# A two-layer expert kernel on one core: whole last products of the second layer, halves only in the third product, and 28 short zero products in front

## The chip, the cores and the metric

One core of a Trainium2 chip. The metric is the device time of one execution of the kernel, in microseconds (us).

## What is computed

```python
def _L0_cond_ref(x, indices, W1, b1, W2, b2, We, be):
    h = jax.nn.gelu(jnp.einsum('bni,ih->bnh', x, W1) + b1, approximate=False)
    shared_x = jnp.einsum('bnh,ho->bno', h, W2) + b2
    expert_x = jnp.einsum('bnh,bhp->bnp', h, We[indices]) + be[indices][:, None, :]
    return jnp.concatenate([shared_x, expert_x], axis=-1)

def _L1_cond_ref(x, subject_id, weight, bias):
    return jnp.einsum('bnh,boh->bno', x, weight[subject_id]) + bias[subject_id][:, None, :]

x = x + _L0_cond_ref(x, idx, W1, b1, W2, b2, We, be)
x = x + _L1_cond_ref(x, idx, L1_weight, L1_bias)
```

x is (2, 1024, 256) in float32, the hidden width is 1024, and each of the two batch entries picks one of eight experts.

## The kernel before

The 2048 tokens are cut into NT = 4 tiles of TOK = 512 tokens. Tokens lie along the free dimension, features on the 128 partitions, so 256 features are two row blocks (k on the input side, c on the output side) and the 1024 hidden features are NJ = 8 blocks (j). Three products run per tile: product A (x by W1, into the banks a_ps, 32 steps s = 8t + j), product B (the gelu output h by the second layer's weights v, into y_ps[0] and y_ps[1]) and product C (x1 = x + y + bias, by the layer L1's weights l1, into z_ps[0] and z_ps[1]). The identity is added to l1, so that product C holds the second residual too.

Each float32 operand is split into a rounded part (hi) and a rest (lo), and each product is three matmuls: weights lo by hi, weights hi by hi, weights hi by lo. ScalarE (ACT) makes the hi parts, VectorE (DVE) the lo parts. Product B runs LAG = 4 steps behind product A. Every engine's order is written out by hand; semaphores release one engine to another.

At the end, after the last product A, four steps of product B are left, for both row blocks, then product C of tile 3:

- lines 712 to 715: row block c = 0 of product B, four steps of three matmuls of 512 columns (`product_b`, L633 to L635); then row block c = 1 in two halves of 256 columns (`product_b_last`, L697 to L699), all twelve matmuls of the first half, then the twelve of the second half into the spare bank `y_last` = a_ps[2], which releases DVE after each half.
- `residual_x1` (L441) forms x1_full of c = 0 on DVE, `residual_x1_last` (L524, L526, L533) that of c = 1, ACT rounds it into x1_hi (L325), DVE subtracts it into x1_lo (L447, L529, L536). All go in halves for the last tile.
- `product_c_last` (L680, L681, L684) goes half by half of the columns: in each half both k, in each k both c. The second half uses the banks a_ps[0] and a_ps[1].
- The output of c = 0 is made by ACT (L377), a half at a time, and sent from ACT's own queue (L380); that of c = 1 is made by DVE (L458), a half at a time, and sent from SP (L267). Four transfers of 128 KB each.

In front of everything `warm_up` (L552 to L556) multiplies zeros: WARM = 12 matmuls of 128 columns, two of 512 columns into z_ps[0], and one of 512 columns into each of a_ps[0] and a_ps[1], which opens these two banks for the half-wise first steps (L566).

Of the kernel before, what the change touches and what calls it, by code (L numbers as in the profile page):

```python
# [27 lines left out]
P = 128  # L28
TOK = 512
# [4 lines left out]
WARM = 12  # L34
# [23 lines left out]
def columns(t, NT):  # L58
    return [slice(0, TOK)] if t < NT - 1 else [slice(0, HALF), slice(HALF, TOK)]


def out_pieces(NT, OC):
    return [(t, c, cols) for t in range(NT) for c in range(OC) for cols in columns(t, NT)]


def two_layer_kernel(nc, xw, idx, b1, expert_w, expert_b, out):
# [34 lines left out]
    with ExitStack() as ctx:  # L101
# [36 lines left out]
        y_last = a_ps[2]  # L138

        def z_bank(c, n):  # L140

            return z_ps[c] if n == 0 else a_ps[c]

# [4 lines left out]
        def x1_count(t, c, n):  # L148

            return OC * t + c * len(columns(t, NT)) + n + 1  # L150

        def out_count(t, c, n):

            return OC * t + n * OC + c + 1
# [28 lines left out]
        y_last_done = sem("y_last_done")  # L183
        x1_most = sem("x1_most")
# [15 lines left out]
        def out_part(t, c, n):  # L200
            cols = columns(t, NT)[n]
            return stretch(out, (t * OC + c) * TOK + cols.start, cols.stop - cols.start)
# [4 lines left out]
        def _(sp):  # L207
# [49 lines left out]
            for t in range(NT):  # L257
                for n, cols in enumerate(columns(t, NT)):
                    if t < NT - 1:
                        for c in range(OC):  # L260
                            sp.wait_ge(o_ready, out_count(t, c, n))
                            sp.dma_start(out_part(t, c, n), o_sb[:, t % 2, c, cols]).then_inc(stored[t % 2], 16)
                    else:

                        c = OC - 1
                        sp.wait_ge(o_ready, OC * t + n + 1)
                        sp.dma_start(out_part(t, c, n), o_sb[:, t % 2, c, cols]).then_inc(stored[t % 2], 16)  # L267
            for n in range(2):
                sp.wait_ge(stored[n], 16 * OC * sum(len(columns(t, NT)) for t in range(n, NT, 2)))
# [21 lines left out]
        def _(act):  # L291
# [28 lines left out]
            def split_x1_hi(t, c):  # L320
                for n, cols in enumerate(columns(t, NT)):
# [51 lines left out]
            def last_out(n, cols):  # L373

                t, c = NT - 1, 0
                act.wait_ge(z_done, out_count(t, c, n))
                nc.scalar.activation(o_sb[:, t % 2, c, cols], z_bank(c, n)[:, cols], ACT.Identity,  # L377
                                     bias=eb_col[:, t // TPB, OC + c:OC + c + 1]).then_inc(o_last_ready, 1)
                act.wait_ge(o_last_ready, n + 1)
                act.dma_start(out_part(t, c, n), o_sb[:, t % 2, c, cols]).then_inc(stored[t % 2], 16)  # L380

            act.wait_ge(eb_in[B - 1], 16)
            act.wait_ge(stored[(NT - 1) % 2], 16 * OC * ((NT - 1) // 2))
            for n, cols in enumerate(columns(NT - 1, NT)):
                last_out(n, cols)

        @block.vector
        def _(dve):
# [42 lines left out]
            def residual_x1(t, c):  # L431
# [8 lines left out]
                for cols in columns(t, NT):  # L440
# [3 lines left out]
            def split_x1_lo(t, c):  # L444
                for n, cols in enumerate(columns(t, NT)):
# [5 lines left out]
            def residual_out(t):  # L451
# [3 lines left out]
                for n, cols in enumerate(columns(t, NT)):  # L455
                    for c in range(0 if t < NT - 1 else OC - 1, OC):
                        dve.wait_ge(z_done, out_count(t, c, n))
                        nc.vector.tensor_scalar(o_sb[:, t % 2, c, cols], z_bank(c, n)[:, cols],  # L458
                                                eb_col[:, b, OC + c:OC + c + 1], None,
                                                ALU.add).then_inc(o_ready, 1)  # L460
# [56 lines left out]
            def residual_x1_last():  # L517


                t, c = NT - 1, OC - 1  # L520
                first, second = columns(t, NT)
                bias = eb_col[:, t // TPB, c:c + 1]
                dve.wait_ge(y_last_done, 1)
                nc.vector.scalar_tensor_tensor(x1_full[:, t % 2, c, first], y_ps[c][:, first], bias,  # L524
                                               x_raw[:, t, c, first], ALU.add, ALU.add).then_inc(x1_ready, 1)
                nc.vector.scalar_tensor_tensor(x1_full[:, t % 2, c, second], y_ps[c][:, second], bias,  # L526
                                               x_raw[:, t, c, second], ALU.add, ALU.add).then_inc(x1_most, 1)
                dve.wait_ge(x1_hi_ready, x1_count(t, c, 0))
                nc.vector.tensor_tensor(x1_lo[:, t % 2, c, first], x1_full[:, t % 2, c, first],  # L529
                                        x1_hi[:, t % 2, c, first].bitcast(F32), ALU.subtract).then_inc(x1_lo_ready, 1)  # L530
                dve.wait_ge(y_last_done, 2)
                dve.wait_ge(x1_most, 1)
                nc.vector.tensor_tensor(x1_full[:, t % 2, c, second], y_last[:, second],  # L533
                                        x1_full[:, t % 2, c, second], ALU.add).then_inc(x1_ready, 1)
                dve.wait_ge(x1_hi_ready, x1_count(t, c, 1))
                nc.vector.tensor_tensor(x1_lo[:, t % 2, c, second], x1_full[:, t % 2, c, second],  # L536
                                        x1_hi[:, t % 2, c, second].bitcast(F32), ALU.subtract).then_inc(x1_lo_ready, 1)
# [8 lines left out]
        def _(pe):  # L546
            def warm_up():
# [94 lines left out]
            def product_c(t):  # L642
# [7 lines left out]
                for k in range(KI):  # L650
                    hi, lo = x1_hi[:, t % 2, k], x1_lo[:, t % 2, k]
                    pe.wait_ge(x1_hi_ready, x1_count(t, k, 0))
                    for c in range(OC):
                        if k == 0 and t >= 1:
                            pe.wait_ge(o_ready, OC * (t - 1) + c + 1)
# [11 lines left out]
            def product_c_last():  # L667
# [4 lines left out]
                for n, cols in enumerate(columns(t, NT)):  # L672
                    for k in range(KI):
                        hi, lo = x1_hi[:, t % 2, k, cols], x1_lo[:, t % 2, k, cols]
                        pe.wait_ge(x1_hi_ready, x1_count(t, k, n))
                        for c in range(OC):
                            if k == 0 and n == 0:
                                pe.wait_ge(o_ready, OC * (t - 1) + c + 1)
                            z, out_cols = z_bank(c, n)[:, cols], slice(c * P, (c + 1) * P)
                            nc.tensor.matmul(z, l1_lo[:, b, k, out_cols], hi, start=(k == 0), stop=False)  # L680
                            nc.tensor.matmul(z, l1_hi[:, b, k, out_cols], hi, start=False, stop=False)  # L681
                            if c == 0:
# [84 lines left out]
```

## Time and profile before

| | us |
|---|---|
| median of 3 runs | 107.29 (107.23 to 107.8) |
| the profiled execution, its own time | 107.21 |
| its span, from first to last instruction | 105.4 |
| TensorE busy | 101.9 (97%) |
| ScalarE busy | 59.0 (56%) |
| VectorE busy | 54.8 (52%) |
| DMA moved | 7.17 MB |

The profile is one execution. Its own time is 1.8 us above the span, and 0.08 us below the median. In its chain of work that ended last each step is followed back to what released it. Starts and durations in the timeline are from the start of the span. A matmul's duration reaches beyond the start of the next one, since they are pipelined: the distance from start to start is what a matmul costs in a stream. A timeline row with xN holds N instructions, from the first one's start to the last one's end.

### The profile page before, as it was taken

Reading aid. Unit: us, or ns where it says so; the run is one execution under the profiler, and the core shown is the slowest. Engines: PE = TensorE matmul, PEld = TensorE weight load, DVE = VectorE, ACT = ScalarE, POOL = GpSimd, SP = SyncE. Lnnn points to the kernel's source line nnn. Section 1 sums busy time; section 2 is a strip of 40 time slices with the busy share of each in tenths; the row PEclk is TensorE's granted clock in tenths of the full one; section 3 lists DMA queues with packets and bytes.
Section 4 is the critical chain, followed back from the end, with each engine's and each line's share of the span. In section 5 each row is a group of like instructions: output and inputs, shape, how many; then the busy total and the mean of one; then the engine's idle time right before and its main releaser. Section 6 shows DMA issues by size and latency. Waiting matters only on the chain.

```text
span 105.4 us, 1322 instructions
## 1 busy us (share of the span) xinstructions
PE 101.9 (97%) x478; PEld 84.4 (80%) x478; DVE 54.8 (52%) x99; ACT 59.0 (56%) x104; POOL 1.4 (1%) x7
## 2 busy tenths in 40 slices
PE   6999999999999999999999999999999999999990
PEld 5578888888888888888888888888888888888980
DVE  0768788754499670272229560254226820227941
ACT  5349998996689643444449470444448540440450
POOL 5000000000000000000000000000000000000000
PEclk9999999999999999999999999999999999999999
DMA  2989899000000000005000000004000000004114
GB/s 77 261 233 306 260 385 375 2 0 0 0 0 3 3 0 0 6 0 199 0 0 0 0 0 0 0 6 166 33 0 0 0 0 0 0 0 163 42 51 148
DMA packets 5192, 7.17 MB, mean 68 GB/s; under 512 B 834, under 2 KB 3138, under 8 KB 5186
## 3 DMA queue, kind: packets, MB, share of 16 engines
q1 hardware_dynamic: 4864, 6.82, 19.6%
q10 hardware_dynamic: 290, 0.26, 0.7%
q8 instruction: 4, 0.07, 0.3%
q0 software_dynamic: 32, 0.00, 0.1%
q14 instruction: 2, 0.02, 0.0%
HBM read 4.99 MB, written 2.10 MB: 67 GB/s over the span
## 4 chain that ended last, share of the span: by engine, by line
PE 97%; DVE 0%; issue 0%
PE y_ps L634 13%; PE y_ps L635 13%; PE y_ps L633 13%; PE a_ps L618 12%; PE a_ps L615 12%; PE a_ps L612 12%; PE z_ps L662 3%; PE z_ps L658 3%; PE z_ps L657 3%; PE a_ps L566 2%; PE a_ps L596 1%; PE z_ps L552 1%; PE a_ps L594 1%; PE a_ps L591 1%; PE z_ps L554 1%; PE a_ps L556 1%
## 5 line engine op out<-in xcount | busy, mean ns | idle before, releaser
L428 DVE TENSOR_TENSOR h_lo<-h_full,h_hi 128x512 fp32r<-128x512 f32 x32 | 22.1, 690 | 38.4 <-ACT h_full L317 38.2
L316 ACT ACTIVATE h_hi<-a_ps,b_col 128x512 fp32r<-128x512 f32 x32 | 22.1, 689 | 32.6 <-PE a_ps L618 31.9
L634 PE MATMUL y_ps<-h_hi,v_hi 128*128 128x512 f32 x60 | 23.4, 389 | 0.0
L633 PE MATMUL y_ps<-h_hi,v_lo 128*128 128x512 f32 x60 | 23.4, 389 | 0.0
L635 PE MATMUL y_ps<-h_lo,v_hi 128*128 128x512 f32 x60 | 23.3, 389 | 0.0
L317 ACT ACTIVATE h_full<-a_ps,b_col 128x512 f32<-128x512 f32 x32 | 21.9, 685 | 0.0
L618 PE MATMUL a_ps<-x_hi,w_lo 128*128 128x512 f32 x56 | 21.8, 389 | 0.0
L612 PE MATMUL a_ps<-x_hi,w_hi 128*128 128x512 f32 x56 | 21.8, 389 | 0.0
L615 PE MATMUL a_ps<-x_lo,w_hi 128*128 128x512 f32 x56 | 21.8, 389 | 0.0
L633 PEld LDWEIGHTS y_ps<-h_hi,v_lo 128*128 128x128 f32 x60 | 11.3, 188 | 2.4
L634 PEld LDWEIGHTS y_ps<-h_hi,v_hi 128*128 128x128 f32 x60 | 11.3, 188 | 2.3
L635 PEld LDWEIGHTS y_ps<-h_lo,v_hi 128*128 128x128 f32 x60 | 11.3, 188 | 2.3
L615 PEld LDWEIGHTS a_ps<-x_lo,w_hi 128*128 128x128 f32 x56 | 10.5, 188 | 2.2
L612 PEld LDWEIGHTS a_ps<-x_hi,w_hi 128*128 128x128 f32 x56 | 10.5, 188 | 2.2
L618 PEld LDWEIGHTS a_ps<-x_hi,w_lo 128*128 128x128 f32 x56 | 10.5, 188 | 2.1
L325 ACT ACTIVATE x_hi<-x_full 128x512 fp32r<-128x512 f32 (+1 forms) x10 | 5.5, 548 | 5.8 <-DVE x_full L441 3.9
L441 DVE SCALAR_TENSOR_TENSOR x_full<-y_ps,eb_col,x_raw 128x512 f32<-128x512 f32 (+1 forms) x8 | 5.2, 683 | 3.7 <-PE y_ps L635 3.6
L458 DVE TENSOR_SCALAR o_sb<-z_ps,eb_col 128x512 f32<-128x512 f32 (+1 forms) x7 | 4.7, 707 | 0.1
L447 DVE TENSOR_TENSOR x_lo<-x_full,x_hi 128x512 fp32r<-128x512 f32 (+1 forms) x8 | 4.7, 619 | 0.1
L657 PE MATMUL z_ps<-x_hi,l_lo 128*128 128x512 f32 x12 | 4.7, 389 | 0.0
L658 PE MATMUL z_ps<-x_hi,l_hi 128*128 128x512 f32 x12 | 4.7, 389 | 0.0
L391 DVE TENSOR_TENSOR x_lo<-x_raw,x_hi 128x512 fp32r<-128x512 f32 x7 | 4.6, 685 | 0.2 <-ACT x_hi L337 0.2
(81 smaller groups left out, 87.0 us busy)
## 6 DMA issues: line engine op xcount, KB each, us to landing
x_raw<-xw SPq DMA_DIRECT2D x7, 256.0 KB, 4.9
out<-o_sb SPq DMA_DIRECT2D x6, 256.0 KB, 2.1
ex_raw<-expert_w SPq DMA_DIRECT2D x2, 384.0 KB, 4.9
w_raw<-xw SPq DMA_DIRECT2D x4, 128.0 KB, 2.7
w_raw<-xw SPq DMA_DIRECT2D x2, 256.0 KB, 4.2
w_raw<-xw SPq DMA_DIRECT2D x2, 192.0 KB, 4.1
w_raw<-xw SPq DMA_DIRECT2D x1, 384.0 KB, 4.3
x_raw<-xw SPq DMA_DIRECT2D x2, 128.0 KB, 2.2
```

The lines of the kernel that those rows point to most:

```text
L316: nc.scalar.activation(h_hi[:, s % H_SLOTS], a_ps[s % A_BANKS][:], ACT.Gelu, bias=b1_col[:, j:j + 1])
L317: nc.scalar.activation(h_full[:, s % H_SLOTS], a_ps[s % A_BANKS][:], ACT.Gelu, bias=b1_col[:, j:j + 1]).then_inc(gelu_done, 1)
L325: nc.scalar.activation(x1_hi[:, t % 2, c, cols], x1_full[:, t % 2, c, cols], ACT.Copy).then_inc(x1_hi_ready, 1)
L428: nc.vector.tensor_tensor(h_lo[:, n], h_full[:, n], h_hi[:, n].bitcast(F32), ALU.subtract).then_inc(h_ready, 1)
L612: nc.tensor.matmul(bank[:], w1_hi[:, k, j], x_hi[:, t, k], start=(k == 0), stop=False)
L615: nc.tensor.matmul(bank[:], w1_hi[:, k, j], x_lo[:, t, k], start=False, stop=False)
L618: last = nc.tensor.matmul(bank[:], w1_lo[:, k, j], x_hi[:, t, k], start=False, stop=(k == KI - 1))
L633: nc.tensor.matmul(y_ps[c][:], v_lo[:, b, j, out_cols], h_hi[:, n], start=(j == 0), stop=False)
L634: nc.tensor.matmul(y_ps[c][:], v_hi[:, b, j, out_cols], h_hi[:, n], start=False, stop=False)
L635: last = nc.tensor.matmul(y_ps[c][:], v_hi[:, b, j, out_cols], h_lo[:, n], start=False, stop=(j == NJ - 1))
L657: nc.tensor.matmul(z_ps[c][:], l1_lo[:, b, k, out_cols], hi, start=(k == 0), stop=False)
L658: nc.tensor.matmul(z_ps[c][:], l1_hi[:, b, k, out_cols], hi, start=False, stop=False)
```

## The change

The number of zero matmuls in front of 128 columns goes from 12 to 20, the two of 512 columns go away, and each of the two 512-column ones that open a_ps[0] and a_ps[1] becomes four of 128 columns: 28 short ones in all.

At the end, product B of row block c = 1 is no longer in halves: `product_b_last`, the spare bank and `residual_x1_last` go away, and both row blocks are twelve matmuls of 512 columns. x1 of c = 0 is formed, rounded and split whole, that of c = 1 in halves. Product C of tile 3 has a new order: first k = 0 (row block 0 whole, row block 1 in halves), then k = 1 in halves, arranged so that what needs the second half's lo part comes late, row block 0 is finished first, then the first half of row block 1, then its second half. The output of row block 0 becomes one whole tile made by ACT and sent by SP (256 KB); the first half of row block 1 is made by DVE and sent by SP, the second half is made by ACT and sent from ACT's queue (128 KB each).

```diff
-WARM = 12
+WARM = 20
...
-def columns(t, NT):
-    return [slice(0, TOK)] if t < NT - 1 else [slice(0, HALF), slice(HALF, TOK)]
+def columns(t, c, NT, OC):
+
+    return [slice(0, TOK)] if t * OC + c < NT * OC - 1 else [slice(0, HALF), slice(HALF, TOK)]
...
         def z_bank(c, n):
 
-            return z_ps[c] if n == 0 else a_ps[c]
...
+            return z_ps[c] if n == 0 else a_ps[0]
...
+            t, c = NT - 1, OC - 1
+            sp.wait_ge(o_last_ready, c)
+            sp.dma_start(out_part(t, 0, 0), o_sb[:, t % 2, 0]).then_inc(stored[t % 2], 16)
+            sp.wait_ge(o_ready, OC * t + 1)
+            sp.dma_start(out_part(t, c, 0), o_sb[:, t % 2, c, 0:HALF]).then_inc(stored[t % 2], 16)
...
-            for n, cols in enumerate(columns(NT - 1, NT)):
-                last_out(n, cols)
+            for c, n, cols in [(0, 0, slice(0, TOK)), (OC - 1, 1, slice(HALF, TOK))]:
+                act.wait_ge(z_done, z_count(t, c, n))
                 nc.scalar.activation(o_sb[:, t % 2, c, cols], z_bank(c, n)[:, cols], ACT.Identity,
                                      bias=eb_col[:, t // TPB, OC + c:OC + c + 1]).then_inc(o_last_ready, 1)
...
+            act.wait_ge(o_last_ready, OC)
+            act.dma_start(out_part(t, c, n), o_sb[:, t % 2, c, cols]).then_inc(stored[t % 2], 16)
...
-            for c in range(OC - 1):
+            for c in range(OC):
                 residual_x1(NT - 1, c)
                 split_x1_lo(NT - 1, c)
-            residual_x1_last()
             residual_out(NT - 1)
...
-                for _ in range(2):
-                    nc.tensor.matmul(z_ps[0][:], zeros[:, 0:P], zeros, start=True, stop=True)
                 for j in range(2):
-                    nc.tensor.matmul(a_ps[j][:], zeros[:, 0:P], zeros, start=True, stop=False)
+                    for n in range(0, TOK, P):
+                        nc.tensor.matmul(a_ps[j][:, n:n + P], zeros[:, 0:P], zeros[:, 0:P], start=(n == 0), stop=False)
...
+                for c in range(OC):
+                    if c == 0:
+                        pe.wait_ge(x1_hi_ready, x1_count(t, 0, 0))
+                    pe.wait_ge(o_ready, z_count(t - 1, c, 0))
+                    for n, cols in enumerate(columns(t, c, NT, OC)):
+                        product(c, n, l1_lo, 0, x1_hi, cols, start=True)
+                        product(c, n, l1_hi, 0, x1_hi, cols)
+                        if c == 0:
+                            pe.wait_ge(x1_lo_ready, x1_count(t, 0, 0))
+                        product(c, n, l1_hi, 0, x1_lo, cols)
+                for n, cols in enumerate((first, second)):
+                    pe.wait_ge(x1_hi_ready, x1_count(t, 1, n))
+                    product(0, 0, l1_lo, 1, x1_hi, cols)
+                    product(0, 0, l1_hi, 1, x1_hi, cols)
+                pe.wait_ge(x1_lo_ready, x1_count(t, 1, 0))
+                product(0, 0, l1_hi, 1, x1_lo, first)
+                product(1, 0, l1_lo, 1, x1_hi, first)
+                pe.wait_ge(x1_lo_ready, x1_count(t, 1, 1))
+                product(0, 0, l1_hi, 1, x1_lo, second, stop=True).then_inc(z_done, 1)
+                product(1, 0, l1_hi, 1, x1_hi, first)
+                product(1, 0, l1_hi, 1, x1_lo, first, stop=True).then_inc(z_done, 1)
+                product(1, 1, l1_lo, 1, x1_hi, second)
+                product(1, 1, l1_hi, 1, x1_hi, second)
+                product(1, 1, l1_hi, 1, x1_lo, second, stop=True).then_inc(z_done, 1)
...
-            for s in range(STEPS - LAG, STEPS):
-                product_b(s, range(OC - 1))
-            for n in range(len(columns(NT - 1, NT))):
-                product_b_last(n)
+            for c in range(OC):
+                for s in range(STEPS - LAG, STEPS):
+                    product_b(s, [c])
             product_c(NT - 1)
```

## Rows read from the trace of the kernel before

**Rows 1.** The page's busy times, and its chain of work that ended last, by engine.
```profile
PE 101.9 (97%) x478; PEld 84.4 (80%) x478; DVE 54.8 (52%) x99; ACT 59.0 (56%) x104; POOL 1.4 (1%) x7
...
PE 97%; DVE 0%; issue 0%
```

**Rows 2.** Timeline of the tail, TensorE: whole ones, first half, first and last of product C.
```profile
94.06 0.39 PE L633 MATMUL y_ps<-h_hi,v_lo 128*128 128x512 f32 x1
...
96.55 0.39 PE L635 MATMUL y_ps<-h_lo,v_hi 128*128 128x512 f32 x1
...
96.78 0.28 PE L697 MATMUL y_ps<-h_hi,v_lo 128*128 128x256 f32 x1
...
99.65 0.28 PE L680 MATMUL z_ps<-x_hi,l_lo 128*128 128x256 f32 x1
...
102.41 0.28 PE L684 MATMUL a_ps<-x_lo,l_hi 128*128 128x256 f32 x1
```

**Rows 3.** Timeline of the tail: the steps from a matmul to DVE and to ACT.
```profile
96.98 0.88 DVE L441 SCALAR_TENSOR_TENSOR x_full<-y_ps,eb_col,x_raw 128x256 f32<-128x256 f32 x2 [0.77 <-PE y_ps L635]
...
97.50 0.81 ACT L325 ACTIVATE x_hi<-x_full 128x256 fp32r<-128x256 f32 x2 [3.33 <-DVE x_full L441]
...
97.95 0.81 DVE L447 TENSOR_TENSOR x_lo<-x_full,x_hi 128x256 fp32r<-128x256 f32 x2
...
102.05 0.28 PE L684 MATMUL a_ps<-x_lo,l_hi 128*128 128x256 f32 x1
...
102.37 0.47 ACT L377 ACTIVATE o_sb<-a_ps,eb_col 128x256 f32<-128x256 f32 x1 [0.88 <-PE a_ps L684]
...
102.73 0.48 DVE L458 TENSOR_SCALAR o_sb<-a_ps,eb_col 128x256 f32<-128x256 f32 x1 [0.88 <-PE a_ps L684]
```

**Rows 4.** Timeline of the tail: the issues of the last tile's four outputs.
```profile
101.52 0.38 ACTq L380 DMA_DIRECT2D out<-o_sb  x1
...
101.88 1.70 SPq L267 DMA_DIRECT2D out<-o_sb  x2
...
102.88 0.34 ACTq L380 DMA_DIRECT2D out<-o_sb  x1
```

**Rows 5.** Stretches: length, busy time per engine, then TensorE clock, DMA share, GB/s.
```profile
0.79:2.03 1.24, 1.24 (x13) 1.24 (x13) 0.06 (x1) 0.72 (x1) 0.79 (x2) 1.00 0.16 54
...
96.40:97.80 1.40, 1.40 (x12) 1.32 (x11) 0.82 (x2) 0.30 (x1) 0.00 (x0) 1.00 0.99 370
...
103.30:103.70 0.40, 0.00 (x0) 0.00 (x0) 0.00 (x0) 0.00 (x0) 0.00 (x0) 1.00 0.00 0
103.70:104.60 0.90, 0.00 (x0) 0.00 (x0) 0.00 (x0) 0.00 (x0) 0.00 (x0) 1.00 0.87 291
104.60:105.40 0.80, 0.00 (x0) 0.00 (x0) 0.00 (x0) 0.00 (x0) 0.00 (x0) 1.00 0.00 0
```

**Rows 6.** Timeline of the head: start, duration, engine, line, operation, idle before.
```profile
0.79 1.44 PE L552 MATMUL z_ps<-const-float32-0.0 128*128 128x128 bf16 x12 [0.79 <-PEq L751]
...
2.03 1.06 PE L554 MATMUL z_ps<-const-float32-0.0 128*128 128x512 bf16 x2
...
2.88 1.04 PE L556 MATMUL a_ps<-const-float32-0.0 128*128 128x512 bf16 x2
2.88 0.15 PEld L556 LDWEIGHTS a_ps<-const-float32-0.0 128*128 128x128 bf16 x1 [0.28 <-issue]
...
3.34 0.29 DVE L465 CAST x_hi<-x_raw 128x256 fp32r<-128x256 f32 x1 [0.24 <-DMA x_raw<-xw]
3.67 0.43 DVE L467 TENSOR_TENSOR x_lo<-x_raw,x_hi 128x256 fp32r<-128x256 f32 x1
...
3.78 0.47 PE L566 MATMUL a_ps<-x_hi,w_hi 128*128 128x256 f32 x2
...
4.15 0.51 PE L566 MATMUL a_ps<-x_lo,w_hi 128*128 128x256 f32 x2
```

**Rows 7.** The page's costliest groups: ACT reading a bank whole, mean ns of one.
```profile
L317 ACT ACTIVATE h_full<-a_ps,b_col 128x512 f32<-128x512 f32 x32 | 21.9, 685 | 0.0
```

More of the change, by code:

```diff
@@ L439, in residual_x1 @@
                     dve.wait_ge(eb_in[b], 16)
-                for cols in columns(t, NT):
+                for cols in columns(t, c, NT, OC):
                     nc.vector.scalar_tensor_tensor(x1_full[:, t % 2, c, cols], y_ps[c][:, cols], eb_col[:, b, c:c + 1],
@@ L444, in split_x1_lo @@
             def split_x1_lo(t, c):
-                for n, cols in enumerate(columns(t, NT)):
+                for n, cols in enumerate(columns(t, c, NT, OC)):
                     dve.wait_ge(x1_hi_ready, x1_count(t, c, n))
@@ L454, in residual_out @@
                     dve.wait_ge(stored[t % 2], 16 * OC * (t // 2))
[L455 to L460, printed above, removed]
+                for c in range(0 if t < NT - 1 else OC - 1, OC):
+                    cols = columns(t, c, NT, OC)[0]
+                    dve.wait_ge(z_done, z_count(t, c, 0))
+                    nc.vector.tensor_scalar(o_sb[:, t % 2, c, cols], z_ps[c][:, cols],
+                                            eb_col[:, b, OC + c:OC + c + 1], None, ALU.add).then_inc(o_ready, 1)
             nc.vector.memset(warm_act[:], 0.0).then_inc(warm_set, 1)
@@ L671, in product_c_last @@
                 b = t // TPB
[L672 to L682, printed above, removed]
-                                pe.wait_ge(x1_lo_ready, x1_count(t, k, n))
-                            last = nc.tensor.matmul(z, l1_hi[:, b, k, out_cols], lo, start=False, stop=(k == KI - 1))
-                            if k == KI - 1:
-                                last.then_inc(z_done, 1)
@@ L688, in product_b_last @@
-            def product_b_last(n):
-                c, b, cols = OC - 1, (NT - 1) // TPB, columns(NT - 1, NT)[n]
-                out_cols = slice(c * P, (c + 1) * P)
-                bank = y_ps[c] if n == 0 else y_last
-                for s in range(STEPS - LAG, STEPS):
-                    j, m = s % NJ, s % H_SLOTS
-                    new, end = n == 1 and s == STEPS - LAG, s == STEPS - 1
-                    nc.tensor.matmul(bank[:, cols], v_lo[:, b, j, out_cols], h_hi[:, m, cols], start=new, stop=False)
-                    nc.tensor.matmul(bank[:, cols], v_hi[:, b, j, out_cols], h_hi[:, m, cols], start=False, stop=False)
-                    last = nc.tensor.matmul(bank[:, cols], v_hi[:, b, j, out_cols], h_lo[:, m, cols],
-                                            start=False, stop=end)
-                last.then_inc(y_last_done, 1)
+                first, second = columns(t, OC - 1, NT, OC)
@@ new lines, in product @@
+                def product(c, n, w, k, x, cols, start=False, stop=False):
+                    return nc.tensor.matmul(z_bank(c, n)[:, cols], w[:, b, k, c * P:(c + 1) * P], x[:, t % 2, k, cols],
+                                            start=start, stop=stop)
+                for c in range(OC):
+                    if c == 0:
+                        pe.wait_ge(x1_hi_ready, x1_count(t, 0, 0))
+                    pe.wait_ge(o_ready, z_count(t - 1, c, 0))
+                    for n, cols in enumerate(columns(t, c, NT, OC)):
+                        product(c, n, l1_lo, 0, x1_hi, cols, start=True)
[3 more added lines that the diff above has]
+                        product(c, n, l1_hi, 0, x1_lo, cols)
@@ L710, in _ @@
                     product_b(s - LAG, range(OC))
[L712 to L715 removed]
+            for c in range(OC):
+                for s in range(STEPS - LAG, STEPS):
+                    product_b(s, [c])
             product_c(NT - 1)
```

62 lines of the change are left out of this document (13 added, 49 removed).

## The prediction, made before the changed kernel was run

> **What bounds the kernel now.** I read the page first, for what the chain of work that ended last is made of: TensorE holds 97% of it, and the other engines are busy for about half of the span [rows 1]. So in the middle only matmul time counts, and the change touches nothing there. Two places are left: the head, where TensorE waits for its first data, and the tail, where the work passes from TensorE to ScalarE (ACT) and VectorE (DVE) and then to the DMA queues. For both I read the timeline, which shows who starts after whom, and for the end the stretches, whose DMA share and rate show when bytes move.
>
> The reader is to see this in the tail. The last matmul starts at 102.41 [rows 2], DVE takes it up at 102.73 and is done at 102.73 + 0.48 = 103.21 [rows 3]; SP issues the last transfer, whose issue ends at 101.88 + 1.70 = 103.58 and so began at about 103.24, and ACT's queue issued its last one at 102.88 [rows 4]. No byte moves from 103.30 to 103.70, then 0.90 us carry the 256 KB of both transfers at 87% share, and from 104.60 nothing moves until the span ends at 105.40 [rows 5]. So the end is: issue, 0.85 us until the first bytes (102.88 to about 103.73), one block of two transfers that lie close behind each other, and about 0.8 us of landing and closing. The first two of the four outputs, issued at 101.52 and 101.88 [rows 4], are out before that block begins.
>
> **The head.** It keeps its columns: before 12 x 128 + 4 x 512 = 3584, after 28 x 128 = 3584. The twelve short ones take (2.03 - 0.79) / 12 = 0.103 us each, the long ones (2.88 - 2.03) / 2 = 0.425 us and (3.78 - 2.88) / 2 = 0.45 us with the handover [rows 6]. Sixteen short ones in place of four long ones cost 16 x 0.103 = 1.65 us against 1.75 us, between 0 and 0.1 us less. A gain there would be cut off: the first real matmul, at 3.78, needs x_hi, which DVE finishes at 3.34 + 0.29 = 3.63, and the next pair needs x_lo, done at 3.67 + 0.43 = 4.10, and starts at 4.15 [rows 6]. I take no gain. A loss is possible if the sequence of 28 loads and products doesn't keep the pace; the nearest row for it is the zeros' weight load of 0.15 us [rows 6]. At that pace sixteen cost 16 x 0.15 = 2.40 us, 0.65 more, of which about 0.15 is covered by the wait for x_lo (two matmuls of 0.12 from 3.78 are done at 4.02, the pair behind starts at 4.15). The ends are -0.1 and +0.5; I take 0, since twelve such pairs in a row kept 0.103.
>
> The pace of the zeros is that of the lower of the two clock levels, since 512 columns in 0.425 us are 1.2 GHz, although the granted clock of that stretch is written as 1.00 [rows 5, 6]. The Trainium skill says, on the page "TensorE: Matmul & The Clock Gate" (section "Wait — 56ns, not 53.3ns?"), that a cold matmul costs its columns at 1.2 GHz and nothing fixed: 106.7 ns against 426.7 ns for four times the columns, so a change of 0. The same section says that with hardware decode off a matmul costs the sequencer some 62 ns; an estimate from that page's figure, with load and product both paying it, is 0.124 us a pair, 16 x 0.017 = 0.27 us more in the head. The twelve rows at 0.103 speak against the second and for the first.
>
> **Product B at the end.** The twelve whole matmuls before the first half one take 96.78 - 94.06 = 2.72 us, 0.227 each [rows 2]. The 24 half ones of row block 1 take 99.65 - 96.78 = 2.87 us, 0.12 each [rows 2]. Twelve whole ones take 2.72 us: 0.15 us less. Product C would start at 96.78 + 2.72 = 99.50 in place of 99.65. These are matmuls on the chain, so the 0.15 is real on TensorE. The page named above (section "Back-to-back issue gap") gives 2.5 ns as the fixed part of a warm matmul; by it, twelve matmuls fewer would give 0.03 us. The trace has 0.12 against 0.227 / 2 = 0.113, 0.007 more for each half, and so 24 x 0.007 = 0.16 for the twelve pairs, and the trace is used.
>
> **Product C.** Before, 24 halves, (102.41 - 99.65) / 23 = 0.12 each, 2.88 us. After, 3 whole and 18 halves: 3 x 0.227 + 18 x 0.12 = 2.84 us, 0.04 less. Now the waits. What hid x1 of row block 1 before was that its first half was formed beside the second half of product B. After, all of it waits for the last matmul of product B, which starts at 99.50 - 0.23 = 99.27:
> - DVE takes up a whole matmul 96.98 - 96.55 = 0.43 after its start [rows 2, 3]: first half 99.70; the second 0.40 later (two in 0.88, one 0.48), 100.10.
> - ACT starts 97.50 - 96.98 = 0.52 behind DVE [rows 3]: 100.22 and 100.62.
> - DVE's lo part starts 97.95 - 97.50 = 0.45 behind ACT [rows 3]: 100.67 and 101.07. One half takes 0.42 there (two in 0.81, 0.39 apart).
> - TensorE's weight load starts 0.05 after the producer's end (4.10 to 4.15 [rows 6]) and leads its matmul by 0.12 in the stream. So hi of the first half lets a matmul start at 100.22 + 0.42 + 0.05 + 0.12 = 100.81, hi of the second at 101.21, lo of the first at 101.26, lo of the second at 101.66.
>
> TensorE wants them in this order. The nine matmuls of k = 0 end their issue at 99.50 + 0.68 + 6 x 0.12 = 100.90: the first half is there (100.81). The second half's hi is wanted at 101.14 and there at 101.21: a stall of 0.07. The first half's lo is wanted at 101.45, there; the second half's at 101.69, there at 101.66. The cover is thus nine matmuls, 1.40 us, and is almost used up; anything that makes this ladder longer by d costs d. I take 0.07, with 0 and 0.25 as ends. So the third lo matmul of row block 0 starts at 99.50 + 0.68 + 12 x 0.12 + 0.07 = 101.69, the last of the first half of row block 1 at 101.93, the very last at 102.29, against 102.41 before. TensorE gains 0.12 (-0.15 - 0.04 + 0.07).
>
> The other edits have a cover. x1 of row block 0 whole starts at 96.98 and needs about 0.7 + 0.7 + 0.7, until 99.1, before DVE is wanted at 99.70 and TensorE at 99.50 wants the hi part, done at about 98.4. The waits on the previous tile's outputs, and on its stores, are long met: tile 2's outputs move from 96.40 to 97.80 [rows 5].
>
> **The outputs.** ACT takes up a half 102.37 - 102.05 = 0.32 after its matmul starts [rows 3], a whole bank takes 0.69 [rows 7]. Row block 0: 101.69 + 0.32 = 102.01, done 102.70, SP issues at 102.73, its first bytes 0.85 later, 103.58. Row block 1, first half: DVE from 101.93 + 0.32 = 102.25 to 102.73; SP is issuing then, so its second issue is at about 103.1, bytes from 103.95. SP thus has one transfer queued behind the whole one. Second half: 102.29 + 0.32 = 102.61, and ACT is free by then (one ACTIVATE behind another starts 0.1 before the first ends: 102.6); done at 102.61 + 0.47 = 103.08, ACT's queue issues at 103.12, bytes from 103.97. The last issue comes 0.12 earlier than before (103.12 against 103.24).
>
> But how many bytes are still to move? 256 KB + 128 KB + 128 KB, all in one block, where before 256 KB stood in it. Two 256 KB transfers took 0.99 x 1.40 = 1.39 us, 0.69 each; two of 128 KB took 0.87 x 0.90 = 0.78 us, 0.39 each [rows 5]. The DMA engines were all busy in the former. The block becomes 0.69 + 0.78 = 1.47 us, and it starts at 103.58 in place of 103.73. It has no hole: the others arrive at 103.95 to 103.97, before the whole one is through at 104.27. It ends at 105.05, where the same reading of before gives 103.73 + 0.78 = 104.51. That is +0.54 us, = +0.69 for the whole tile in the block, -0.15 for its earlier start. The landing behind it stays.
>
> The Trainium skill, page "DMA: Bandwidth & Descriptors", section "Rules for kernel authors", advises to merge small transfers into one large one. The stretches [rows 5] show what merging gives here: 0.69 in place of 0.78 for the same bytes, 0.09 us of engine time. By the rule the outputs would be cheaper after the change, not dearer; the result that this would give stands with the first rival.
>
> **Sum.** Head 0; TensorE's last matmul 0.12 earlier, which no longer sets the end; DMA block +0.54. Profiled execution: 107.21 + 0.54 = 107.75 us. The profiled one lies 0.08 below the median; both kernels would have that, and I leave it to the range.
>
> **Rivals.**
> 1. *The transfers don't share a limit* (faster side). If the three transfers ran beside each other, the last issue would set the end, and it comes 0.12 earlier: 107.09. For it: the whole tile is issued 0.4 before the others. Against it: share 0.99 at 370 GB/s with just two transfers in flight, and 291 GB/s at share 0.87 with transfers of two different queues [rows 5]. It would decide if the whole tile were issued 0.69 before the others, at 102.4, where it is 102.73. Chance 0.10. The skill's rule on merging, named above, comes out on this side too.
> 2. *The short zeros don't keep pace.* Price +0.5 on the head, with 107.75 it gives 108.25. It needs pairs at 0.15 in place of 0.103. Chance 0.08. The estimate from the skill's 62 ns, in the head's part, lies on this side.
> 3. *The ladder DVE, ACT, DVE, TensorE is longer than read*, and TensorE stalls by 0.25 in place of 0.07: the block starts 0.18 later, 107.93. Half instructions of two engines in a chain leave no slack. Chance 0.17.
> 4. *The block is cheaper than the sum of its parts.* TensorE's stall is 0 (0.07 earlier), and the two halves join the whole one without the gaps that their own 0.78 for 256 KB has: at 370 GB/s throughout the 512 KB take 1.42 in place of 1.47, and a first issue at 102.5 is not out of reach if ACT hands over sooner than the 0.32 read from a half. Together about 0.3 less: 107.45. Against it: the nearest rows give none of the three alone more than 0.1. Chance 0.12.
>
> The forecast, 107.6 to 107.9, has 0.53. The range is 107.2 to 108.15: it holds the forecast, rivals 3 and 4, and leaves out rival 1 and most of rival 2, 0.17. A change of 0.5%, 0.54 us, is about what a measurement of this kernel can tell from none, and the forecast against the median of 107.29 is +0.46, or +0.54 against its own execution; so it lies on the bound itself. Faster by over 0.5% needs 106.75, which none of the cases gives: 0.03. Slower by over 0.5%: rivals 2 and 3 and four tenths of the forecast, 0.08 + 0.17 + 0.22 = 0.47, of which I take 0.46. Within 0.5%: the rest, 0.51.
>
> **What would show it.** In the profile after: twelve whole matmuls for row block 1 of product B in 2.72 us; a gap on TensorE of about 0.07 in the k = 1 part of product C; ACT's whole output of 0.69 us; SP's issue at about 102.7; a DMA stretch of 1.4 to 1.5 us at full share, without a hole, in place of 0.9. In the head: the first real matmul at 3.78 and its second pair at 4.15, as before. The prediction is wrong if the first real matmul moves by more than 0.1, if the last stretch of DMA is not longer by about 0.6, or if the last bytes end before 104.7.

## The result, and the profile after

The changed kernel takes 1.0068 times the time of the kernel before, with a 95% interval of 1.0043 to 1.0093: slower by 0.73 us, between 0.46 and 1.0. The medians are 108.32 us (107.61 to 108.87, 8 runs) and 107.41 us (107.23 to 107.8, 8 runs); they lie 0.91 us apart, inside that interval. The profiled execution took 108.50 us with a span of 106.6 us, where the one before had 107.21 and 105.4 (its busy times are in [rows 1]). The two profiled executions lie 1.29 us apart, more than the medians.

The page after: busy times, and the chain by engine.

```profile
PE 102.4 (96%) x475; PEld 85.8 (80%) x475; DVE 53.8 (50%) x95; ACT 58.8 (55%) x103; POOL 1.4 (1%) x7
...
PE 95%; ACT 1%; issue 0%; ACTq 0%
```

TensorE still holds nearly the whole chain, so the page alone doesn't say where 1.2 us of span came from. The timeline does, if it is cut at one point that both kernels have: the start of the first of the last matmuls of product B on row block 1. In the kernel before, it is at 96.78 [rows 2]. In the changed kernel's timeline of TensorE it is at 97.41:

```profile
97.41 0.39 PE L602 MATMUL y_ps<-h_hi,v_lo 128*128 128x512 f32 x1
...
100.13 0.39 PE L644 MATMUL z_ps<-x_hi,l_lo 128*128 128x512 f32 x1
...
101.65 0.28 PE L644 MATMUL z_ps<-x_hi,l_hi 128*128 128x256 f32 x1
...
101.76 0.34 PE L644 MATMUL z_ps<-x_hi,l_lo 128*128 128x256 f32 x1
...
101.94 0.28 PE L644 MATMUL z_ps<-x_hi,l_hi 128*128 128x256 f32 x1
...
102.29 0.28 PE L644 MATMUL z_ps<-x_lo,l_hi 128*128 128x256 f32 x1
...
102.88 0.28 PE L644 MATMUL a_ps<-x_lo,l_hi 128*128 128x256 f32 x1
```

So 0.63 us were lost before this point and the rest behind it. Call this point the cut, and what follows it the tail. With one more digit, the tail is 105.44 - 96.78 = 8.66 us before and 106.65 - 97.41 = 9.23 us after, +0.57.

**The tail.** Row block 1 of product B takes 100.13 - 97.41 = 2.72 us against 2.87 [rows 2]. The one stall on TensorE is at 101.76: the next matmul starts 0.18 later in place of 0.12. The last matmul starts 102.88 - 97.41 = 5.47 behind the cut, where it was 102.41 - 96.78 = 5.63 [rows 2]: TensorE gained 0.16. What it released, in the timeline of all engines:

```profile
102.68 0.69 ACT L376 ACTIVATE o_sb<-z_ps,eb_col 128x512 f32<-128x512 f32 x1 [1.02 <-PE z_ps L644]
...
102.91 0.48 DVE L452 TENSOR_SCALAR o_sb<-z_ps,eb_col 128x256 f32<-128x256 f32 x1 [0.79 <-PE z_ps L644]
103.27 0.47 ACT L376 ACTIVATE o_sb<-a_ps,eb_col 128x256 f32<-128x256 f32 x1
103.39 0.33 SPq L262 DMA_DIRECT2D out<-o_sb  x1
103.77 0.39 ACTq L379 DMA_DIRECT2D out<-o_sb  x1
103.77 0.43 SPq L264 DMA_DIRECT2D out<-o_sb  x1
```

Three transfers are issued within 0.4 us, the whole tile first. The last issue is at 103.77 - 97.41 = 6.36; before, it was at 103.24 - 96.78 = 6.46 [rows 4, 2]. And yet the end came later. The stretches show why (length, busy time per engine, clock, DMA share, GB/s; they answer to the last three lines of [rows 5]):

```profile
103.50:104.20 0.70, 0.00 (x0) 0.00 (x0) 0.00 (x0) 0.24 (x1) 0.00 (x0) 1.00 0.00 0
104.20:105.80 1.60, 0.00 (x0) 0.00 (x0) 0.00 (x0) 0.00 (x0) 0.00 (x0) 1.00 0.95 328
105.80:106.60 0.80, 0.00 (x0) 0.00 (x0) 0.00 (x0) 0.00 (x0) 0.00 (x0) 1.00 0.00 0
```

One stretch of 1.6 us at share 0.95 carries 512 KB, where 0.90 us carried 256 KB. The closing 0.8 us are the same. Before, the first two of the four transfers had moved in a stretch of their own:

```profile
102.20:103.30 1.10, 0.49 (x5) 0.28 (x3) 0.48 (x1) 0.47 (x1) 0.00 (x0) 1.00 0.70 238
```

At 238 GB/s these are the 256 KB of two transfers, and nothing moved from 103.30 to 103.70 [rows 5], so these bytes did not hold up the last two transfers.

**The head.** The 28 short zeros end where the 16 did, and the first real matmul starts at 3.79, as before [rows 6]. Behind it the two traces part:

```profile
2.88 1.06 PE L525 MATMUL a_ps<-const-float32-0.0 128*128 128x128 bf16 x8
...
3.79 0.77 PE L535 MATMUL a_ps<-x_hi,w_hi 128*128 128x256 f32 x2
...
4.36 0.63 PE L535 MATMUL a_ps<-x_lo,w_hi 128*128 128x256 f32 x2
...
4.78 0.65 PE L535 MATMUL a_ps<-x_hi,w_hi 128*128 128x256 f32 x2
...
5.23 0.98 PE L535 MATMUL a_ps<-x_hi,w_lo 128*128 128x256 f32 x4
...
6.05 0.40 PE L535 MATMUL a_ps<-x_lo,w_hi 128*128 128x256 f32 x2
...
6.29 0.40 PE L560 MATMUL a_ps<-x_hi,w_hi 128*128 128x512 f32 x1
```

The four at 5.23 are (6.05 - 5.23) / 4 = 0.205 us apart, the lower of TensorE's two levels (256 columns at 1.2 GHz are 0.213), and only those from 6.05 on are 0.12 apart, near 0.107 for 2.4 GHz. In the trace of before the same four, at 4.74, already had the 0.12 pace. The first matmul of 512 columns starts at 6.29 where it started at 5.46, as these rows of the kernel before show:

```profile
4.74 0.64 PE L566 MATMUL a_ps<-x_hi,w_lo 128*128 128x256 f32 x4
5.22 0.40 PE L566 MATMUL a_ps<-x_lo,w_hi 128*128 128x256 f32 x2
5.46 0.40 PE L591 MATMUL a_ps<-x_hi,w_hi 128*128 128x512 f32 x1
```

Of these 0.83 us, 0.63 are left at the cut. The granted clock is written as 1.00 throughout in both, so in the head the pace of the matmuls shows the level better than that column. The experiments had to tell whether the short zeros put off this rise.

### The profile page after: what moved, and what is told of

It reads as the page before. It is cut to its first block, busy times and chain, and to the rows that moved or that the text cites. A ratio compares the mean times of both kernels' runs of the same rounds, so it can differ in the third digit from the quotient of the medians.

```text
span 106.6 us, 1308 instructions
## 1 busy us (share of the span) xinstructions
PE 102.4 (96%) x475; PEld 85.8 (80%) x475; DVE 53.8 (50%) x95; ACT 58.8 (55%) x103; POOL 1.4 (1%) x7
## 4 chain that ended last, share of the span: by engine, by line
PE 95%; ACT 1%; issue 0%; ACTq 0%
PE y_ps L604 14%; PE y_ps L602 14%; PE y_ps L603 14%; PE a_ps L587 12%; PE a_ps L581 12%; PE a_ps L584 12%; PE z_ps L626 3%; PE z_ps L631 3%; PE z_ps L627 3%; PE a_ps L535 2%; PE z_ps L522 2%; PE z_ps L644 2%; PE a_ps L560 1%; PE a_ps L565 1%; PE a_ps L563 1%; ACT o_sb L376 1%
## 5 line engine op out<-in xcount | busy, mean ns | idle before, releaser
L602 PE MATMUL y_ps<-h_hi,v_lo 128*128 128x512 f32 x64 | 24.9, 389 | 0.0
L603 PE MATMUL y_ps<-h_hi,v_hi 128*128 128x512 f32 x64 | 24.9, 389 | 0.0
L604 PE MATMUL y_ps<-h_lo,v_hi 128*128 128x512 f32 x64 | 24.9, 389 | 0.0
L604 PEld LDWEIGHTS y_ps<-h_lo,v_hi 128*128 128x128 f32 x64 | 12.0, 188 | 2.5
L603 PEld LDWEIGHTS y_ps<-h_hi,v_hi 128*128 128x128 f32 x64 | 12.0, 188 | 2.5
L602 PEld LDWEIGHTS y_ps<-h_hi,v_lo 128*128 128x128 f32 x64 | 12.0, 188 | 2.4
L435 DVE SCALAR_TENSOR_TENSOR x_full<-y_ps,eb_col,x_raw 128x512 f32<-128x512 f32 (+1 forms) x9 | 5.9, 691 | 4.2 <-PE y_ps L604 4.2
L441 DVE TENSOR_TENSOR x_lo<-x_full,x_hi 128x512 fp32r<-128x512 f32 (+1 forms) x9 | 5.4, 628 | 0.8 <-ACT x_hi L322 0.7
```

What stands on the lines that cost most here:

```text
L435: nc.vector.scalar_tensor_tensor(x1_full[:, t % 2, c, cols], y_ps[c][:, cols], eb_col[:, b, c:c + 1], x_raw[:, t, c, cols], ALU.add, ALU.a ...
L602: nc.tensor.matmul(y_ps[c][:], v_lo[:, b, j, out_cols], h_hi[:, n], start=(j == 0), stop=False)
L603: nc.tensor.matmul(y_ps[c][:], v_hi[:, b, j, out_cols], h_hi[:, n], start=False, stop=False)
L604: last = nc.tensor.matmul(y_ps[c][:], v_hi[:, b, j, out_cols], h_lo[:, n], start=False, stop=(j == NJ - 1))
```

## The experiments

The cut and the tail are used throughout. The tail hardly varies (8.65 to 8.66 us in four kernels with the tail of before, 9.23 and 9.24 in two with the changed one), while whole times of one kernel scatter over 0.6 to 1.3 us, so a difference of 0.1 us can be read from the tail and not from the times. The heads differ in the zeros alone: before, e1, e3, g1, g4 and g5 have the zeros of before, and after, e2 and g2 the 28 short ones.

| kernel | first 512-column matmul | cut | last matmul behind the cut | tail | ratio (95%) |
|---|---|---|---|---|---|
| before | 5.46 | 96.78 | 5.63 | 8.66 | 1 |
| after | 6.29 | 97.41 | 5.47 | 9.23 | 1.0068 (1.0043 to 1.0093) |
| e1, tail only | 6.52 | 97.78 | 5.47 | 9.24 | 1.0044 (1.0018 to 1.0070) |
| e2, zeros only | 6.31 | 97.47 | 5.63 | 8.66 | 1.0014 (0.9987 to 1.0041) |
| e3, half bytes | 6.02 | 97.17 | 5.48 | 8.98 | 1.0029 (1.0001 to 1.0056) |
| e4, long zeros | 5.72 | 97.14 | 5.63 | 8.65 | 0.9993 (0.9970 to 1.0017) |
| g1, four outputs | 5.87 | 97.01 | 5.47 | 8.93 | 1.0063 (1.0030 to 1.0096) |
| g2, no whole one | 6.46 | 97.62 | 5.48 | 8.62 | one execution |
| g4, cut at 320 | 5.68 | 97.20 | 6.06 | 8.90 | 1.0029 (1.0007 to 1.0051) |
| g5, last step | 6.03 | 97.31 | 5.75 | 8.79 | 0.9985 (0.9963 to 1.0006) |
| h1, 56 zeros | 5.84 | 96.99 | 5.63 | 8.66 | 0.9999 (0.9976 to 1.0023) |

### Each half of the change alone

e1 is the changed kernel with the old zeros:

```diff
-WARM = 20
+WARM = 12
...
+                for _ in range(2):
+                    nc.tensor.matmul(z_ps[0][:], zeros[:, 0:P], zeros, start=True, stop=True)
                 for j in range(2):
-                    for n in range(0, TOK, P):
-                        nc.tensor.matmul(a_ps[j][:, n:n + P], zeros[:, 0:P], zeros[:, 0:P], start=(n == 0), stop=False)
+                    nc.tensor.matmul(a_ps[j][:], zeros[:, 0:P], zeros, start=True, stop=False)
```

> The changed kernel with the zeros of the kernel before (12 short and 4 long ones). Theory A, that the tail alone costs what the sum said: +0.47 to +0.57 us against before (ratio 1.0045 to 1.005), and in the profile the stretch from the first of the last twelve matmuls of product B, row block 1, to the end is 9.2 us against 8.62 before. Theory B, that the transfers share no limit: -0.1 us. Theory C, that the tail costs the whole measured difference: +0.7 us and more.

The tail is 9.24 us and the ratio 1.0044, +0.47 us (0.19 to 0.75). Theory A holds; B falls, since its -0.1 us lies outside the interval. C isn't excluded by the ratio alone, but by the tail: it grew by 0.58 us and no more.

e2 is the kernel before with the 28 short zeros, the same edit the other way round.

> The kernel before with the 28 short zeros of the change and nothing else. Theory D, that the short zeros put off the rise of TensorE's clock level: the halves of the first steps are paced 0.2 us until about 6 us as in the profile of the changed kernel, and the time is +0.3 to +0.7 us. Theory E, that the late rise in that profile was the chance of one execution: within 0.1 us of before, with the rise early in some profiles and late in others whatever the zeros.

Its tail is that of before, to 0.01 us. The rise is late here too: the four matmuls at 5.49 begin slow and end fast.

```profile
4.90 0.80 PE L565 MATMUL a_ps<-x_hi,w_hi 128*128 128x256 f32 x2
5.49 0.74 PE L565 MATMUL a_ps<-x_hi,w_lo 128*128 128x256 f32 x4
6.07 0.40 PE L565 MATMUL a_ps<-x_lo,w_hi 128*128 128x256 f32 x2
```

Yet the time is +0.15 us with an interval of -0.14 to +0.44, which leaves out most of theory D's +0.3 to +0.7, but not all of it. And e1, with the old zeros, has the latest rise of all: its last pair of halves is still 0.21 apart at 6.09, and the first 512-column matmul starts at 6.52.

```profile
5.24 1.05 PE L536 MATMUL a_ps<-x_hi,w_lo 128*128 128x256 f32 x4
6.09 0.63 PE L536 MATMUL a_ps<-x_lo,w_hi 128*128 128x256 f32 x2
6.52 0.49 PE L561 MATMUL a_ps<-x_hi,w_hi 128*128 128x512 f32 x1
6.85 0.39 PE L564 MATMUL a_ps<-x_lo,w_hi 128*128 128x512 f32 x1
```

So a late rise can come without short zeros. Whether they add to it was tried at both ends of their length, on the kernel before.

```diff
-                for _ in range(WARM):
-                    nc.tensor.matmul(z_ps[0][:, 0:P], zeros[:, 0:P], zeros[:, 0:P], start=True, stop=True)
-                for _ in range(2):
+                for _ in range(5):
                     nc.tensor.matmul(z_ps[0][:], zeros[:, 0:P], zeros, start=True, stop=True)
```

> The kernel before with all zeros long: five of 512 columns into the z bank in place of twelve of 128 and two of 512, then the two that open the a banks; 3584 columns as before. Theory D: not slower than before, 0 to 0.3 us less, since there are fewer and longer ones. Theory E: within 0.1 us of before.

e4: 0.9993, which both theories allow. The other end, h1, is e2 with every zero matmul cut in two, 40 of 64 columns into the z bank and 16 into the a banks:

```diff
-                for _ in range(WARM):
-                    nc.tensor.matmul(z_ps[0][:, 0:P], zeros[:, 0:P], zeros[:, 0:P], start=True, stop=True)
...
+                for _ in range(2 * WARM):
+                    nc.tensor.matmul(z_ps[0][:, 0:P // 2], zeros[:, 0:P], zeros[:, 0:P // 2], start=True, stop=True)
...
+                    for n in range(0, TOK, P // 2):
+                        nc.tensor.matmul(a_ps[j][:, n:n + P // 2], zeros[:, 0:P], zeros[:, 0:P // 2], start=(n == 0),
+                                         stop=False)
```

> The kernel before with 56 zeros of 64 columns in front in place of its 12 and 4: again 3584 columns, cut twice as fine as in the change. The e2 run left between -0.1% and +0.4% for 28 of 128 columns. Theory D, that shorter zeros cost because of their number or put off the rise of the clock level: clearly over e2, +0.5 us and more against before, with the first real matmul later than 3.9 us or the rise later than 6 us. If the cost is the pace alone, 56 weight loads at 0.11 us put the first real matmul at 0.8 + 56 x 0.11 = 7.0 us, +3 us. Theory E: first real matmul at 3.8 us, a rise anywhere from 3.8 to 6.7 us as in the ten traces so far, and the time within 0.3 us of before.

h1: 0.9999 (0.9976 to 1.0023), and even 56 pairs of a load and a product keep the pace of their columns. The zeros span (2.90 - 0.80) / 40 = 0.053 us each, and the first real matmul starts at 3.78:

```profile
0.80 2.29 PE L552 MATMUL z_ps<-const-float32-0.0 128*128 128x64 bf16 x40 [0.80 <-PEq L751]
2.90 1.04 PE L555 MATMUL a_ps<-const-float32-0.0 128*128 128x64 bf16 x16
3.78 0.77 PE L566 MATMUL a_ps<-x_hi,w_hi 128*128 128x256 f32 x2
4.35 0.63 PE L566 MATMUL a_ps<-x_lo,w_hi 128*128 128x256 f32 x2
```

7, 16, 28 and 56 zeros of 3584 columns in all give 0.9993, 1, 1.0014 and 0.9999, so the time shows no cost of shorter zeros, and for 56 of them more than 0.25 us is excluded. That fits theory E: the rise comes at another time in each execution. The six kernels with the head of before have their first 512-column matmul anywhere from 5.46 to 6.52 us, and the trace of before is the earliest of all. It isn't proved for the 28 short zeros of the change, though. Their three traces (6.29, 6.31 and 6.46) are all among the four latest of eleven, and a cost of some 0.15 us in time fits every interval here. More traces of one kernel would settle it; there is one trace of each.

### The bytes in the last block

e3 is e1, but SP sends only half of row block 0's columns:

```diff
-            sp.dma_start(out_part(t, 0, 0), o_sb[:, t % 2, 0]).then_inc(stored[t % 2], 16)
+            sp.dma_start(stretch(out, t * OC * TOK, HALF), o_sb[:, t % 2, 0, 0:HALF]).then_inc(stored[t % 2], 16)
```

> As e1, but SP sends only the first half of the columns of the last tile's row block 0 (128 KB of the 256 KB; the other half of that output is left out). Theory A, that the last three transfers share the DMA engines in one block: 0.3 to 0.35 us less than e1 (0.69 becomes 0.39). Theory B, that the last issue sets the end: the same as e1 within 0.05 us.

The issues and the last matmul are where they were, and the tail is 8.98 us, 0.26 less than e1, with a shorter block:

```profile
103.90:105.40 1.50, 0.00 (x0) 0.00 (x0) 0.00 (x0) 0.00 (x0) 0.00 (x0) 1.00 0.80 262
```

Theory B would have the tail unchanged and falls; A said 0.30 to 0.35 less, a little too much. The times differ by 0.15 points, 0.16 us, well inside their intervals.

g2 is the changed kernel without that transfer at all:

```diff
             sp.wait_ge(o_last_ready, c)
-            sp.dma_start(out_part(t, 0, 0), o_sb[:, t % 2, 0]).then_inc(stored[t % 2], 16)
...
-                sp.wait_ge(stored[n], 16 * sum(t % 2 == n for t, _, _ in out_pieces(NT, OC)))
+                sp.wait_ge(stored[n], 16 * (sum(t % 2 == n for t, _, _ in out_pieces(NT, OC)) - n))
```

> The changed kernel without the 256 KB transfer of the last tile's row block 0 (that part of the output is left out). Tail as defined for g1; 9.24 us after, 8.97 us in e3 with 128 KB of it. Theory A: the other two transfers cannot begin to move before about 7.1 us, so e3 has already reached the floor: 8.9 us, no more than 0.1 below e3, and 0.3 to 0.35 below after. Theory A', every byte in the block counts: another 0.35 less, 8.6 us. Theory B: 9.24 us as after.

The tail is 8.62 us. Theory A as written down for this run fell: e3 was no floor. Theory A', 8.6 us, holds. The stretches and issues of g2 say why:

```profile
104.00:104.50 0.50, 0.00 (x0) 0.00 (x0) 0.00 (x0) 0.00 (x0) 0.00 (x0) 1.00 0.00 0
104.50:105.45 0.95, 0.00 (x0) 0.00 (x0) 0.00 (x0) 0.00 (x0) 0.00 (x0) 1.00 0.82 276
```

```profile
103.70 0.33 SPq L263 DMA_DIRECT2D out<-o_sb  x1
103.99 0.38 ACTq L378 DMA_DIRECT2D out<-o_sb  x1
```

With nothing in front of it, SP's transfer of row block 1 is issued at 103.70 - 97.62 = 6.08 in place of 6.36 behind the cut, because SP is not held by the issue of the whole one. The block starts only 0.1 later than with the whole tile and carries 256 KB. So the whole tile costs 9.23 - 8.62 = 0.61 us: 0.70 for its bytes less 0.09 for its earlier start. In stretches of 0.05 us the length of the last block can be read directly: 0.90 us before and 0.92 in g2 (two transfers of 128 KB), 1.34 in e3 (three), 1.62 after (two and the whole tile). Every transfer in the block counts, by bytes: 0.42 to 0.46 us for each 128 KB, and 1.62 - 0.92 = 0.70 us for the 256 KB in one.

### Other ways to cut the tail

g1 separates TensorE's order from the size of the outputs: product B whole, as in the change, product C in halves with k outermost, and the four outputs of 128 KB as before. The part of its edit that orders k = 1:

```diff
-                for n, cols in enumerate(columns(t, NT)):
-                    for k in range(KI):
...
+                for n in range(2):
+                    pe.wait_ge(x1_hi_ready, x1_count(t, 1, n))
+                    for c in range(OC):
+                        product(c, n, l1_lo, 1, x1_hi)
+                        product(c, n, l1_hi, 1, x1_hi)
+                    pe.wait_ge(x1_lo_ready, x1_count(t, 1, n))
+                    for c in range(OC):
+                        product(c, n, l1_hi, 1, x1_lo, stop=True).then_inc(z_done, 1)
```

> The kernel before with product B of the last row block whole, as in the change, and product C in halves with k outermost, so that x1 of row block 1 is needed late; the four outputs of 128 KB and their issuers stay as before, and so do the zeros. Read by the tail, from the start of the first of the last twelve (or 24) matmuls of product B, row block 1, to the end of the span: 8.66 us before, 9.24 us after. Theory A, one DMA block: the first output comes out late (its last matmul 4.64 us after that start in place of 3.83), all four transfers lie in one block of 4 x 0.39 = 1.56 us from 6.31 on, and the tail is 8.8 us, 0.4 less than after although the last matmul ends as early. Theory B, the last issue sets the end: 8.66 - 0.15 = 8.5 us.

The last matmul is at 5.47 behind the cut, as early as after, the tail 8.93 us: 0.27 above before although TensorE is 0.16 faster. Theory A had the direction, with 8.8 us; B's 8.5 falls. The ratio, 1.0063, says more than the tail, but in four of the ten executions 2.5 to 2.9 us of the time lie outside the span, where it is 1.8 in the others and in before. By the spans alone, with medians of 106.0 and 105.8 us, g1 is 0.2 us slower, as the tail has it. The block of four transfers, 512 KB, is again one:

```profile
103.35:105.15 1.80, 0.00 (x0) 0.00 (x0) 0.00 (x0) 0.13 (x1) 0.00 (x0) 1.00 0.88 291
105.15:105.95 0.80, 0.00 (x0) 0.00 (x0) 0.00 (x0) 0.00 (x0) 0.00 (x0) 1.00 0.00 0
```

The bytes themselves move from 103.45 to 105.12, 1.67 us. So the same 512 KB in four transfers take only 0.05 us longer than in the changed kernel's three, and the block starts 6.44 us behind the cut in place of 6.79, since the first half needn't wait for the whole tile. Of the 0.57 us of the change, the new order, which brings all outputs into one block, thus costs 0.27, and the whole tile in place of two halves the other 0.30; the last matmul starts at the same point in g1 and in the changed kernel. What the old order of halves had bought is that two transfers were through before the last two could begin to move.

g4 cuts the last tile at column 320 in place of 256 in `columns` (SPLIT = 320). g5 keeps the halves of product B for its last step alone and covers x1 of row block 1 with nine matmuls of k = 0.

```diff
-    return [slice(0, TOK)] if t < NT - 1 else [slice(0, HALF), slice(HALF, TOK)]
+    return [slice(0, TOK)] if t < NT - 1 else [slice(0, SPLIT), slice(SPLIT, TOK)]
```

> The kernel before with the last tile cut at column 320 in place of 256, so that the last pieces are 192 columns. Theory A: the last two transfers are 96 KB, 0.30 us each, and the last DVE step is 0.06 shorter: tail 8.5 us, 0.1 to 0.2 less than before. If x1 of the larger first part comes too late for product C, TensorE stalls and the tail is 8.7 or more.

The tail is 8.90 us, 0.24 longer, and not by stalls on x1: the last matmul starts 6.06 behind the cut in place of 5.63. The two things that theory A counted on are there: the last two transfers move in about 0.8 us in place of 0.9, and the last step of DVE takes 0.42 in place of 0.48. But the pieces of 192 columns cost 0.11 us, hardly less than 256 columns with 0.12:

```profile
102.59 0.27 PE L685 MATMUL a_ps<-x_lo,l_hi 128*128 128x192 f32 x1
102.70 0.28 PE L681 MATMUL a_ps<-x_hi,l_lo 128*128 128x192 f32 x1
102.81 0.27 PE L682 MATMUL a_ps<-x_hi,l_hi 128*128 128x192 f32 x1
```

A piece of 320 columns costs 0.147 us here (100.44 to 101.76 for nine), so 24 pairs of the two cost about 0.43 us more than 24 pairs of 256, which is the delay of the last matmul.

g5's edit:

```diff
-                for s in range(STEPS - LAG, STEPS):
+                for s in range(STEPS - 1, STEPS):
                     j, m = s % NJ, s % H_SLOTS
-                    new, end = n == 1 and s == STEPS - LAG, s == STEPS - 1
+                    new, end = n == 1, True
...
+            for s in range(STEPS - LAG, STEPS - 1):
+                product_b(s, [OC - 1])
```

> The kernel before with only the last of the four steps of product B, row block 1, in halves, and product C ordered so that nine matmuls of k = 0 cover x1 of row block 1; outputs as before. Theory A: the last matmul starts 0.11 earlier, all four outputs move in one block of 1.56 us from about 6.0 on, tail 8.5 us, 0.1 to 0.2 less than before. If the ladder from TensorE over DVE and ACT back is longer than read from before, stalls add up and the tail is 8.7 or more.

The tail is 8.79 us, 0.13 longer than before. TensorE stalls where x1 of row block 1 is awaited: one matmul starts 0.24 and the next 0.22 behind the one before, where 0.12 is the pace.

```profile
102.36 0.28 PE L676 MATMUL a_ps<-x_hi,l_hi 128*128 128x256 f32 x1
...
102.60 0.39 PE L676 MATMUL a_ps<-x_lo,l_hi 128*128 128x256 f32 x1
...
102.82 0.28 PE L676 MATMUL a_ps<-x_hi,l_lo 128*128 128x256 f32 x1
```

So the last one comes 0.12 later than before, not 0.11 earlier. The ratio is 0.9985 (0.9963 to 1.0006), no gain that could be told from none, and the tail speaks against one. No version tried is faster than the kernel before by more than its interval.

## Why the prediction was right or wrong

The sum, +0.54 us or 107.75 us, had the right sign and lay inside the interval of the measured difference, 0.46 to 1.0 us, toward its lower end. The measured ratio on the forecast's own starting point gives 107.29 x 1.0068 = 108.02 us, inside the range of 107.2 to 108.15; the median of the eight runs after, 108.32, is above it. The chances leaned the wrong way, 0.51 for a change within 0.5%, 0.46 for slower.

- *Product B, -0.15 us*: right, 2.72 against 2.87 us.
- *Product C, -0.04 and a stall of 0.07*: right in place and nearly in size. One matmul is 0.06 late, at the wait for the second half's hi part of x1, and the last one starts 5.47 behind the cut (sum: 102.29 - 96.78 = 5.51). Rival 3, a stall of 0.25, fell with it.
- *ACT and DVE take up a half 0.32 after its matmul starts*: a bit short. All three outputs were taken up 0.39 later (102.29 to 102.68, 102.52 to 102.91, 102.88 to 103.27; for the third, ACT was also busy with the whole tile until 103.37, and the rows don't tell the two apart). Small errors cancelled, and SP's first issue is 5.98 behind the cut where the sum had 5.95.
- *The last transfers form one block, +0.69 for the whole tile and -0.15 for its earlier start*: right in kind, and the term that carries the result. The tail grew by 0.57 us for 0.54. The start was right, 6.79 behind the cut for 103.58 - 96.78 = 6.80. Rival 1, that the transfers share no limit, fell with e1, e3 and g2; rival 4, a cheaper block, with the block's 1.62 us. The Trainium skill, on the page "DMA: Bandwidth & Descriptors", section "Rules for kernel authors", advises to merge small transfers into one large one. It is borne out in the rate, about 0.70 us for 256 KB in one against 0.86 in two. Still merging lost 0.30 us here (after against g1), since the merged tile lets the last block start 0.35 us later and saves 0.05 us in it.
- *0.39 us for each 128 KB*: mis-sized. That was share times time; what the end waits for is the time itself, 0.43 us each with the engines not quite full. It made no difference for the change, whose other two transfers stood in the block before too, but it made the expectation of e3 0.04 us wrong, and in part that of g1, 0.13 us wrong, whose block also began at 6.44 where 6.31 was expected.
- *Head 0, with "the first real matmul at 3.78 and its second pair at 4.15, as before"*: right for the first matmul, not contradicted by the times (e2: +0.15 us, -0.14 to +0.44), wrong for the second pair, at 4.36. The step that failed there was to read the timeline of one execution as the kernel's head. The level of TensorE's clock had risen early in that execution. The reading of its first pair, two matmuls 0.12 apart from 3.78, was off too: they start at 3.78 and 3.98. The Trainium skill says, on the page "TensorE: Matmul & The Clock Gate", in section "What you observe", that the moment of the transition varies from run to run; the traces here agree in that, with the first 512-column matmul at 5.46 to 6.52 us in six kernels with the same head. Rival 2, that the short zeros don't keep pace, fell: the 28 end where the 16 did, and h1 kept pace with 56 of them. The prediction's estimate from the 62 ns that the Trainium skill gives on the same page (section "Wait — 56ns, not 53.3ns?") for hardware decode off, 0.124 us a pair, isn't met either: 56 pairs would take 6.9 us, and in h1 they took 3.0.

Of the measured 0.73 us the tail explains 0.57. What is left, 0.16 us, is smaller than the intervals' half width of 0.27, and its cause stays open: the zeros alone gave +0.15 us with an interval across 0, and twice as many gave none.

## What to carry to other kernels

Where a kernel ends with stores, count the bytes that are still to be moved when the last stores can begin to move, about 0.8 us behind their issue here, and not only when the last one is issued. A store that is through by then holds nothing up; the same bytes in the last block cost their whole transfer time, here 0.70 us for 256 KB against 0.16 us that TensorE gained. A merged store also leaves as late as its last part. Cutting work into halves is paid in matmul time (0.007 us for each half here) and buys early outputs; weigh the one against the other from rows. And compare two profiles piece by piece from a point that both have, since the head can differ by 1 us between executions of the same head code, as the six kernels with the head of before show.

## What was not expected of the hardware

- The clock level rose at very different times although TensorE was busy from 0.8 us on in every trace. The first 512-column matmul started at 5.46 to 6.52 us in the eleven kernels of the table, and the cut mostly followed it, at 96.78 to 97.78 us. Data that arrives late in the head mixes in (in e2 the pair at 4.90 starts 0.63 behind the one at 4.27), so this isn't the clock alone.
- The first real matmul kept the next one waiting for about 0.35 us in ten traces (after: 3.79 to 4.14; the pair spans 0.77 us, the one at 4.36 spans 0.63). In the trace of before, where the level rose earliest, it was 0.20 us (3.78 to 3.98). What causes the wait wasn't tried.
- A float32 matmul of 192 columns costs 0.11 us where 256 cost 0.12 and 320 cost 0.147. The pace stops following the columns below 256; whether the weight load sets that floor wasn't tried.
